# Cross-attention keys and values: eviction, bias and head mask in one DVE instruction

### What does this kernel compute?

```python
x = x + tanh(g_xattn[0]) * attention_A(layernorm(x), ctx, ctx, mask)   # scores, softmax, values = ctx
x = x + tanh(g_ffn[0])   * low_rank_ffn(layernorm(x))                  # gelu between two products
# the block that the change touches
K = ctx @ Wk.T + bk ; V = ctx @ Wv.T + bv      # 16 heads of 8; head h uses keys h, h+16, h+32, ...
x = x + tanh(g_xattn[1]) * (softmax(Q K / sqrt(8)) V @ Wo.T + bo)
x = x + tanh(g_ffn[1])   * (layernorm, self-attention, mixture of 8 experts)(x)
```

### What does the change do?

DVE takes jobs 0 to 7 out of PSUM. One scalar_tensor_tensor for each adds the bias and multiplies with the head mask. The two are taken in DVE's step s for group s, behind everything else of the step; ACT took group s+1 in its step s. A new semaphore, kv_taken, counts them, and replaces the two that told of masked keys and values. POOL makes the head mask ahead of its first reciprocal roots. Jobs from 8 on remain with ACT, which steps its counter by 9 at job 8, once all eight are taken.

```diff
+KV = J_VT3 + 1
@@ POOL
-            def mask_heads(buf, jobs, g):
-                pool.wait_ge(prep_taken, jobs[g] + 1)
-                v = buf[:, g * GT:(g + 1) * GT].rearrange("p (r h) -> p r h", h=H0)
-                nc.gpsimd.tensor_tensor(v, v, spread(head_mask[:, :], GT // H0), ALU.mult).then_inc(
-                    v_masked if jobs is J_VT else k_masked, 1)
-            for g in range(G):
-                rsqrt(A, g)
             after(nc.gpsimd.memset(head_mask[:, :], 1.0))
...
+            for g in range(G):
+                rsqrt(A, g)
@@ POOL, steps
-                if has(s - S_PV_A):
-                    mask_heads(vmT, J_VT, s - S_PV_A)
-                if has(s - S_HIDDEN):
-                    mask_heads(kmT, J_KT, s - S_HIDDEN)
@@ ACT, take
-                nc.scalar.activation(dst, src, fn, **kw).then_inc(prep_taken, 1)
+                if j == KV:
+                    act.wait_ge(kv_taken, KV)
+                nc.scalar.activation(dst, src, fn, **kw).then_inc(prep_taken, KV + 1 if j == KV else 1)
@@ ACT, ahead of the steps and in them
-            act.wait_ge(ld_col, 16)
-            take_kt(0)
-            take_vt(0)
-                if has(s + 1):
-                    take_kt(s + 1)
-                    take_vt(s + 1)
@@ PE
-                    pe.wait_ge(prep_taken, job_before(j))
+                    pe.wait_ge(kv_taken if job_before(j) <= KV else prep_taken, job_before(j))
-                pe.wait_ge(k_masked, g + 1)
+                pe.wait_ge(kv_taken, J_KT[g] + 1)
-                pe.wait_ge(v_masked, g + 1)
+                pe.wait_ge(kv_taken, J_VT[g] + 1)
@@ DVE
+            def take_heads_of(buf, j, g, which):
+                dve.wait_ge(prep_filled, j + 1)
+                nc.vector.scalar_tensor_tensor(buf[:, g * GT:(g + 1) * GT].rearrange("p (r h) -> p r h", h=H0),
+                                               ps[:, job_bank(j), :].rearrange("p (r h) -> p r h", h=H0),
+                                               col[:, which:which + 1], spread(head_mask[:, :], GT // H0),
+                                               ALU.add, ALU.mult).then_inc(kv_taken, 1)
@@ DVE, steps
                 if has(s + 1):
                     normalise(A, s + 1, x0, xn)
+                if has(s):
+                    if s == 0:
+                        dve.wait_ge(head_mask_ready, 1)
+                        dve.wait_ge(ld_col, 16)
+                    take_heads_of(kmT, J_KT[s], s, BK)
+                    take_heads_of(vmT, J_VT[s], s, BV)
```

More of the change, by code:

```diff
@@ L202, in program @@
         ident_ready, moe_const = sem("ident_ready"), sem("moe_const")
-        prep_filled, prep_taken, k_masked, v_masked, vo_ready, c8_ready, c8_filled = (
-            sem(n) for n in ("prep_filled", "prep_taken", "k_masked", "v_masked", "vo_ready", "c8_ready", "c8_filled"))
+        prep_filled, prep_taken, kv_taken, vo_ready, c8_ready, c8_filled, head_mask_ready = (
+            sem(n) for n in ("prep_filled", "prep_taken", "kv_taken", "vo_ready", "c8_ready", "c8_filled", "head_mask_ready"))
         gates_ready, bo_ready = sem("gates_ready"), sem("bo_ready")
@@ L385, in _ @@
                                           base=0, pattern=[[-HD0, H0]], channel_multiplier=1))
-            after(nc.gpsimd.affine_select(out=head_mask[:, :], in_=head_mask[:, :], compare_op=ALU.is_ge, fill=0.0,
-                                          base=HD0 - 1, pattern=[[HD0, H0]], channel_multiplier=-1))
+            nc.gpsimd.affine_select(out=head_mask[:, :], in_=head_mask[:, :], compare_op=ALU.is_ge, fill=0.0,
+                                    base=HD0 - 1, pattern=[[HD0, H0]], channel_multiplier=-1).then_inc(head_mask_ready, 1)
+            for g in range(G):
+                rsqrt(A, g)
             pool.wait_ge(ld_bo, 16)
@@ L472, in take_back @@
                 take(J_BACK + i, wc[:, e:e + 4, :], job(J_BACK + i).rearrange("p (e n) -> p e n", e=4))
[L474 to L478, removed]
             def normalise(s, g, src, dst):
```

### What does the profiler show before the change?

The page is one execution under the profiler, slowest core; times in us unless marked ns, Lnnn a source line. Parts: engine busy times, 40 slices in busy tenths (PEclk is TensorE's granted clock), DMA queues, the critical chain, the costliest instruction groups (busy, mean ns, idle before and its releaser), DMA issues.

```text
span 205.6 us, 3766 instructions
## 1 busy us (share of the span) xinstructions
PE 159.4 (78%) x1379; PEld 125.1 (61%) x1379; DVE 143.9 (70%) x488; ACT 91.8 (45%) x196; POOL 89.2 (43%) x97
## 2 busy tenths in 40 slices
PE   0798598999999968389858924769939899999700
PEld 0254363787877745276636913669839899899700
DVE  1695892375757768997635895359774489699994
ACT  0368637524343723137767229625801343447300
POOL 1342246046196238821281042006699622266652
PEclk9999965899999996969999995578965899999975
DMA  4969960000000000000000000000000000000131
GB/s 127 316 213 332 435 241 2 0 3 0 0 3 2 0 0 3 0 0 0 5 0 0 5 0 3 0 3 0 0 0 3 0 0 0 5 2 10 44 102 51
DMA packets 6228, 9.82 MB, mean 48 GB/s; under 512 B 1081, under 2 KB 4097, under 8 KB 5953
## 3 DMA queue, kind: packets, MB, share of 16 engines
q1 hardware_dynamic: 6210, 9.58, 13.3%
HBM read 8.53 MB, written 1.05 MB: 47 GB/s over the span
## 4 chain that ended last, share of the span: by engine, by line
PE 52%; DVE 24%; ACT 11%; POOL 4%; issue 4%; DMA 3%; SPq 1%; DVEq 0%; POOLq 0%; ACTq 0%
PE ps L653 49%; DVE stats L994 5%; DVE xn L1006 3%; ACT xT L542 3%; PE ps L664 3%; ACT hT L532 3%; DMA x<-in_x 3%; DVE ctxv L1006 3%; DVE mv L998 2%; ACT prob L511 2%; ACT ctxv L494 1%; DVE x L1207 1%; POOL xn L451 1%; POOL ctxv L450 1%; DVE x L1265 1%
## 5 line engine op out<-in xcount | busy, mean ns | idle before, releaser
L345 POOL TENSOR_TENSOR rstd<-veps,minus_half 128x4 f32<-128x4 f32 x19 | 19.9, 1045 | 53.1 <-DVE veps L1001 50.8
L653 PE MATMUL ps<-wc,ctxT 128*128 128x128 f32 x256 | 33.5, 289 | 0.7 <-ACT vmT L627 0.7
L653 PEld LDWEIGHTS ps<-wc,ctxT 128*128 128x128 f32 x256 | 31.4, 201 | 1.6 <-issue 0.8
L1006 DVE TENSOR_SCALAR xn<-x,mv,rstd 128x128 f32<-128x128 f32 x64 | 20.7, 432 | 11.7 <-POOL rstd L345 11.7
L994 DVE BATCH_NORM_STATS2 stats<-x 128x6 f32<-128x128 f32 x96 | 20.9, 280 | 6.5 <-DMA x<-in_x 5.8
L1255 DVE COPY_PREDICATED vmT<-kept,ps 128x256 f32<-128x256 int16 x56 | 19.3, 436 | 3.3 <-PE ps L653 2.0
L653 PE MATMUL ps<-xT,f 128*128 128x512 f32 x32 | 17.1, 660 | 0.8 <-ACT f L461 0.8
L504 ACT ACTIVATE hT<-ps,col 128x512 f32<-128x512 f32 x16 | 11.0, 687 | 11.5 <-PE ps L653 11.5
L653 PEld LDWEIGHTS ps<-f,hT 128*128 128x128 f32 x128 | 14.8, 192 | 1.0 <-issue 0.7
L653 PE MATMUL ps<-f,hT 128*128 128x128 f32 x128 | 14.9, 275 | 0.0
L664 PE MATMUL ps<-ident,xn 128*128 128x128 f32 x64 | 10.1, 280 | 5.9 <-DVE xn L1006 5.9
(11 more groups left out here) (141 smaller groups left out, 338.7 us busy)
## 6 DMA issues: line engine op xcount, KB each, us to landing
w1T<-in_w1b SPq DMA_DIRECT2D x1, 2064.0 KB, 9.6
w2s<-in_w SPq DMA_DIRECT2D x1, 2048.0 KB, 15.2
x<-in_x SPq DMA_DIRECT2D x4, 256.0 KB, 5.8
ctxT<-in_ctx_cols SPq DMA_DIRECT2D x4, 256.0 KB, 5.7
ctxv<-in_ctx SPq DMA_DIRECT2D x4, 256.0 KB, 9.2
out<-xn SPq DMA_DIRECT2D x4, 256.0 KB, 2.3
wT<-in_xattn_w SPq DMA_DIRECT2D x1, 256.0 KB, 4.3
ipT<-in_self_w SPq DMA_DIRECT2D x1, 256.0 KB, 5.1
```

The lines of the kernel that those rows point to most:

```text
L345: nc.gpsimd.tensor_tensor(rstd[:, grp(g)], veps[:, grp(g)], minus_half[:, :], ALU.pow).then_inc(rstd_ready[s], 1)
L653: return nc.tensor.matmul(o, lhsT, rhs, start=start, stop=stop)
L1006: ins = nc.vector.tensor_scalar(dst[:, t, :], src[:, t, :], mv[:, t, 0:1], rstd[:, t:t + 1], ALU.subtract, ALU.mult)
```

### What were the times without the change?

| | before |
|---|---|
| device time, median (range) | 209.09 us (207.54 to 209.26) |
| profiled execution: its time, its span | 207.37 us, 205.6 us |
| PE busy | 159.4 us (78%) |
| DVE busy | 143.9 us (70%) |
| ACT busy | 91.8 us (45%) |
| POOL busy | 89.2 us (43%) |
| one key or value eviction on ACT | 0.68 to 0.71 us |
| one head-mask product on POOL | 1.27 to 1.28 us |

### What did the forecast say?

Until about 28 us waits alternating between DVE, ACT and PE bound the kernel, then PE nearly without a gap to 73 us; steps 0 to 3 add 4.3 us, less half a microsecond: 212.9 us, range 209.0 to 216.0.

### Faster or slower?

The edit cost 1.8% of the run time.

The changed kernel takes 211.93 us (median of four, 211.32 to 212.83) against 208.31 us of the kernel before beside it (207.49 to 209.26): a ratio of 1.0175, 95% interval 1.0102 to 1.0248. It is slower.

What follows compares the result with a forecast made beforehand.

Steps and rivals of the forecast that it cites:

- half a microsecond for overlaps: Taken off the 4.3 us sum of the four steps, for waits that overlap.
- Step 0: First pipeline step, ahead of PE's stretch: new DVE work adds 1.5 us straight on DVE's path.
- Step 1: Next group's value projection waits for DVE's key block; 0.74, 0.94 and scores 0.84 run in sequence: about 1.7 us.
- Step 2: Attention-times-values matmuls (0.68) and the first residual stand behind the same wait: about 1.1 us.
- Step 3: 1.48 us more on DVE, 1.0 us back at the factor instruction; PE's small weight products don't wait: nearly nothing.
- The 1.0 us to be regained from POOL: Factor instruction, 1.26 us beside POOL's mask against 0.23 elsewhere, should give back 1.0 us.
- The way to the other side: Half clock falls inside waits before 28 us; PE work of 32 to 40 us regains about 4: 208.8 (within 1%: 0.20).

### Why was the prediction right, and where it was not?

The forecast was 212.9 us, slower by 4.3 us at the start of PE's long stretch less half a microsecond for overlaps, and 211.93 us was measured (208.31 before, ratio 1.0175). The main cause is that the change frees the PSUM banks of the key and value projections later, and that PE, which issues in order, holds the scores and the first attention-times-values product behind a projection that waits for such a bank. In the profiled pair the weight products started 4.93 us later: 1.27 us up to the first row maximum (step 0 of the pipeline), 1.26 us from there to the second (step 1), 1.16 us from there to the first residual (step 2) and 1.24 us from there to the weight products (step 3). The first is DVE's own new work, the two in the middle, 2.4 us, are the wait, and the last is PE at half clock. Everything after them kept that distance.

**Step 0: 1.5 us of DVE work straight on the path.** Right in kind, 1.27 us in size. The term was mis-priced: the new instruction's row is 0.74 us, as the row it was priced from, but two of them follow each other at 0.66 us. With eight scrap instructions of this kind in the old kernel and no other change, step 0 cost 1.21 us. The Trainium skill, "VectorE: DVE Perf Modes", section on the TRN2 errata, gives 120 cycles plus one per element for a PSUM source, an estimate of 0.66 us for 512 elements at 0.96 GHz; the spacing in the trace agrees.

**Step 1: 1.7 us, since key block, projection and scores now run one after the other.** The mechanism was right, and the size was 1.26 us. The three rows it names (0.74, 0.94 and 0.84 us) add up to 2.5 us, and it does not say which part overlaps. Three runs carry the mechanism. With the evictions merely held back and no new DVE work, this interval grew from 2.88 to 4.76 us. With the projections moved behind the scores, and PE's clock kept full by scrap matmuls, it was 2.88 us again although DVE's instructions stood in it. With the scrap instructions alone it grew by 0.72 us, all of it PE rows at half clock (0.71 us). It is the wait, not the load: DVE had 1.30 us idle there before the change, and the two instructions fit in.

**Step 2: 1.1 us, since the first residual stands behind the same wait.** 1.16 us measured; the held-back evictions alone cost 1.9 us there. DVE's own work would have cost 0.4 of the 1.16 us without a wait: from the second row maximum to the residual's factor it took 3.09 us against 2.70, and then it waited 0.87 us for PE. That taking the wait away would bring the rest back was not shown, as moving the projections held up ACT instead.

**Step 3: nearly nothing.** This is the step that failed. It had two parts. The 1.0 us to be regained from POOL was real as a row (1.26 us to 0.23) and worth nothing up to the weight products: with the eight POOL products left out of the old kernel the second residual came 1.13 us earlier, and the weight products started as before (27.54 us against 27.57). As the forecast had said, they do not wait for it. That kernel's time was a ratio of 0.993 to the old one (0.9876 to 0.9984), a small gain whose place its trace does not show. The Trainium skill, "SBUF — State Buffer", section on the two separate sides, says that DVE and GpSimd hold their shared port pair by an exclusive lock; the old trace agrees, as POOL's product ran from 26.19 to 27.47 us and the DVE row from 26.24 to 27.50. And PE's work between the third exponential and the weight products took 1.24 us longer, which the sum had no term for. It was at half clock: the same transposes and scores took 0.69, 1.40 and 1.05 us against 0.44, 0.84 and 0.61. When two scrap projections filled the 2.2 us in which PE waits just ahead of them, this interval was 6.36 us, as before the change (6.38, against 7.62), and the kernel took 209.01 us, a ratio of 1.0043 to the kernel before in place of 1.0175. So 1.24 of the 4.93 us come from the clock. By the ratios the filling took back about three quarters of the loss. By the traces it was 2.65 us: 1.26 ahead of the weight products, 0.65 behind them, and 0.7 from an earlier start that was not its doing. Whether it would speed up the old kernel as well was not tried.

**The way to the other side: half clock falls early, into the waits, and gives 4 us back.** It went the opposite way. The half clock lasted from 27.5 to 37.7 us before the change and from 29.2 to 42.8 us after it, and its early part lay on work. The first gelu layer's products cost the same 3.75 us in both. The size was too high as well: the 8 us from 32 to 40 us, at a mean of 0.64 of full speed, can give back 2.9 us, not 4. That such a gain exists shows in the changed kernel with the wait filled: its stretch from the weight products to the last group's wide residual took 42.8 us against 45.6.

The deduction of half a microsecond for waits that overlap has no counterpart in the trace. Too high a sum for steps 0 and 1 (0.7 us) and a missing term for the clock (1.2 us) met from opposite sides; that is part of why the total came out near, and it is luck.

What stays open: the profiled executions are 5.1 us apart and the medians 3.6 us, so the forecast of 3.8 us lies nearer to the medians than to the traces that explain them. The old kernel's runs spread over 1.8 us in the first comparison and 4.2 us in the last one, so a single pair of traces cannot say more than that.

### What carries over to other kernels?

Before an eviction is given to another engine, look at what waits for the bank to come free and what stands behind that wait in the queue; in this kernel the wait for it cost 2.4 us in two steps, while the two instructions of 0.66 us cost 1.2 us in the step in which DVE had no idle time and nothing in the step in which it had 1.3 us. Taking a buffer out as soon as it is full, ahead of a place where the engine idles, would follow from this; it was not tried here. And when PE's waits on the path change, read the granted clock behind each: work that falls behind a wait may take twice its time, and an experiment that takes work away from PE can be spoiled by it.

### What did the runs show of the hardware?

- Half clock (1.2 GHz of 2.4) often came behind PE waits of about 2 to 2.8 us that stood among small matmuls: waits of 1.95, 2.24 and 2.77 us were each followed by rows at half clock at once. The length of the wait alone does not decide it. Waits of 1.75 us (evictions held back) and 1.89 us (PE's wait filled later on) were followed by full clock; behind waits of 2.25 us (evictions held back) and 2.32 us (kernel before) full clock lasted another 0.9 and 1.7 us, and then it was half. With the projections moved and the wait filled, it fell 1.5 us behind a wait of only 1.26 us. In the kernel after, waits of 1.27 and 0.96 us were followed by full clock (1.00). What decides the moment these runs don't tell. The Trainium skill, "TensorE: Matmul & The Clock Gate", section "What's actually happening", has the same two levels and makes them depend on how busy PE has been; the granted clock in these traces is 0.50 or 1.00 on either side of each change.
- Scrap matmuls of 1.98 us in one wait kept the clock full over the weight products, at no cost of their own: PE still waited 0.33 us behind them, and the weight products, 3.72 us at half clock in the kernel after, took 1.96 us.
- Taking the half clock away in one place did not take it away for good: it came back at 33.3 us, and a later period was longer in that kernel (88.0 to 94.8 us; 94.0 to 97.4 in the kernel after, 88.9 to 92.3 in the kernel before).
